# Loading the gate stage's input one chunk earlier, in two halves

## The diff under test

The load of a chunk's `localre` is issued as two DMAs, of four of the eight feature groups each. The loads of chunk 0 are issued ahead of the loop; within the loop, chunk c issues those of chunk c+1 ahead of its own loads of `xres`. `localre` had two buffers before and has two after. The stream has four semaphores in place of two, and the first gate matmul waits for both halves.

```diff
-        st_loc = self.new_stream("lre", 2)
+        st_loc = self.new_stream("lre", 4)
...
+        def emit_loc_load(c2):
+            lsl2 = c2 % 2
+            wl = [self.tk_locsp]
+            if loc_rel[lsl2] is not None:
+                wl.append(loc_rel[lsl2])
+            a = st_loc.dma(P, "sy", localre[:, lsl2, 0:4, :],
+                           d["local_sp"][:, 0:4, c2 * 512:(c2 + 1) * 512],
+                           waits=wl)
+            b = st_loc.dma(P, "sy", localre[:, lsl2, 4:8, :],
+                           d["local_sp"][:, 4:8, c2 * 512:(c2 + 1) * 512],
+                           waits=wl)
+            return [a, b]
+
+        loc_toks = {0: emit_loc_load(0)}
         for c in range(NCH):
             lsl = c % 2
-            wl = [self.tk_locsp]
-            if loc_rel[lsl] is not None:
-                wl.append(loc_rel[lsl])
-            ld_loc = st_loc.dma(P, "sy", localre[:, lsl],
-                                d["local_sp"][:, :, c * 512:(c + 1) * 512],
-                                waits=wl)
+            ld_loc = loc_toks[c]
+            if c + 1 < NCH:
+                loc_toks[c + 1] = emit_loc_load(c + 1)
...
-                w = list(w) + [(se, rem_se), ld_loc, self.tk_gec]
+                w = list(w) + [(se, rem_se), self.tk_gec] + ld_loc
```

## The program it belongs to

```python
local  = _local_attention(heads(q), heads(k), heads(v))      # 16 heads of 64
lattn  = softmax(rq @ rk.T / 8 + lat_mask)                   # 64 latent tokens
remote = (lattn @ rv) @ rout_w + rout_b
gate   = sigmoid(local @ gl_w + remote_h @ gr_w)
mixed  = gate * local + (1.0 - gate) * remote_h
x      = _layernorm(x + mixed @ out_w + out_b)
x      = _layernorm(x + ffn(x))      # gate_w, up_w, down_w: 16 experts; shared_*_w: shared expert
```

## Where the time went without the edit

| what | value |
|---|---|
| time, median of 2 runs | 2747.17 us (2745.43 to 2748.9) |
| profiled execution, its time | 2743.81 us |
| its span, slowest core (core 3) | 2742.3 us |
| spans of the 8 cores | 2706.5 to 2742.3 us |
| PE / DVE / ACT / POOL busy | 63% / 30% / 25% / 7% of the span |
| phase 1's chunk work on core 3 | about 709 to 1066 us of the span |
| PE, DVE, ACT, POOL busy from 1066 to 1300 us | 2.74, 9.17, 13.09, 30.66 us of 234 |
| granted TensorE clock from 700 to 1066 us | 0.65 |

### Its profile

How to read it: one execution, slowest core, us unless ns; L and a number is a source line. 1 busy time by engine, 2 the same in 40 slices (tenths; PEclk the granted TensorE clock), 3 DMA queues, 4 the chain that set the end, 5 groups by cost and what they waited for, 6 DMA issues and landing times. The chain is left out here.

```text
span 2742.3 us, 33802 instructions; the slowest of 8 cores (2706.5 to 2742.3 us)
## 1 busy us (share of the span) xinstructions
PE 1721.6 (63%) x11368; PEld 1056.4 (39%) x11368; DVE 814.3 (30%) x2083; ACT 678.9 (25%) x1821; POOL 201.8 (7%) x329
## 2 busy tenths in 40 slices
PE   0858577585345443000239779779788892887886
PEld 0423233332111111000127557557566562655654
DVE  0172644627354433001222222222222220222222
ACT  1254453635312220002611111111111110222222
POOL 1100100000001111111000001000000000000000
PEclk9957768685566566555569889899898896998998
DMA  9644553423786777556744655646546536122112
GB/s 169 110 67 66 70 85 54 65 52 55 129 171 156 164 180 153 137 129 162 221 153 156 210 174 169 201 165 191 188 155 215 167 118 230 54 78 85 55 62 77
DMA packets 185656, 363.18 MB, mean 132 GB/s; under 512 B 30272, under 2 KB 89984, under 8 KB 183952
## 3 DMA queue, kind: packets, MB, share of 16 engines
q0 software_dynamic: 94048, 182.90, 32.9%
q1 hardware_dynamic: 91440, 178.11, 19.4%
HBM read 367.69 MB, written 79.69 MB: 163 GB/s over the span
## 5 line engine op out<-in xcount | busy, mean ns | idle before, releaser
L1481 PE MATMUL ps_u<-y1s,uwb 128*128 128x256 bf16 x2048 | 257.6, 281 | 120.3 <-DMA uwb<-uwbf_sp 120.3
L1481 PEld LDWEIGHTS ps_u<-y1s,uwb 128*128 128x128 bf16 x2048 | 205.6, 101 | 151.3 <-issue 122.3
L1523 DVE TENSOR_TENSOR h_sb<-sg_sb,ps_u 128x512 bf16<-128x512 bf16 x128 | 88.1, 688 | 588.9 <-PE ps_u L1481 588.9
L1464 PE MATMUL ps_g<-y1s,gw_sb 128*128 128x256 bf16 x2048 | 250.6, 277 | 10.3 <-DMA y1s<-y1fm_sp 10.3
L1504 PE MATMUL ps_rt<-dwb,hwst 128*128 128x512 bf16 x1024 | 241.9, 379 | 0.8
L1652 PE MATMUL ps_g<-y1s,sgw 128*128 128x256 bf16 x1024 | 143.5, 287 | 109.5 <-ACT sgs L1668 58.9
L1464 PEld LDWEIGHTS ps_g<-y1s,gw_sb 128*128 128x128 bf16 x2048 | 192.2, 99 | 49.5 <-issue 12.2
L1170 PE MATMUL ps_b<-ident,y1bf 128*128 128x128 bf16 x128 | 16.2, 306 | 270.6 <-ACT y1bf L1150 223.5
L1454 ACT COPY wb_sb<-ps_wb 128x256 f32<-128x256 f32 x128 | 47.7, 372 | 534.2 <-PE ps_wb L1446 534.2
L1652 PEld LDWEIGHTS ps_g<-y1s,sgw 128*128 128x128 bf16 x1024 | 104.2, 102 | 129.3 <-issue 111.7
L1661 PE MATMUL ps_u<-y1s,suw 128*128 128x256 bf16 x1024 | 139.1, 281 | 0.0
(11 more groups left out here) (182 smaller groups left out, 2150.0 us busy)
## 6 DMA issues: line engine op xcount, KB each, us to landing
dwb<-dwbf_sp POOLq DMA_DIRECT2D x128, 512.0 KB, 4.6
uwb<-uwbf_sp SPq DMA_DIRECT2D x128, 512.0 KB, 4.6
ring<-x_all POOLq DMA_DIRECT2D x64, 512.0 KB, 9.2
xres<-x_own SPq DMA_DIRECT2D x16, 512.0 KB, 16.6
gw_sb<-gate_w POOLq DMA_DIRECT2D x4, 2048.0 KB, 40.7
stg<-down_w POOLq DMA_DIRECT2D x16, 512.0 KB, 6.7
y_sp<-y0b SPq DMA_DIRECT2D x16, 512.0 KB, 6.3
dwbf_sp<-stg POOLq DMA_DIRECT2D x16, 512.0 KB, 3.1
```

Source lines behind the costliest of these rows:

```text
L1464: e.matmul(ps_g[:, mh * 256:(mh + 1) * 256], self.gw_sb[:, e_i, cc, mh * 128:(mh + 1) * 128], y1s[:, sl, cc, :], start=(cc == 0), stop=(cc ...
L1481: e.matmul(ps_u[su2][:, mh * 256:(mh + 1) * 256], uwb[:, su, cc, mh * 128:(mh + 1) * 128], y1s[:, sl, cc, :], start=(cc == 0), stop=(cc == ...
L1523: P.op("ve", lambda e, sgsl=sgsl, su2=su2: e.tensor_tensor(out=h_sb[:], in0=sg_sb[:, sgsl, :], in1=ps_u[su2][:], op=OP.mult), waits=[(se, ...
```

## Measured

About level: a run takes 0.38% less time than it did.

The changed kernel is faster by 0.38%: the ratio of its time to that of the kernel before is 0.9962, with a 95% interval of 0.9949 to 0.9976. The medians are 2740.59 us (18 runs) and 2750.09 us (17 runs). Measured again beside other kernels, the same change gave 0.9972 (0.9955 to 0.9990).

A forecast was written before the change was run, and what follows sets the result against it. GpSimd's weight-conversion chain was taken to end phase 1, with localre loads already hidden. Saving 3.4 us at the last chunk and losing 3.4 us at the first summed to about 0 us: 2747 us, range 2737 to 2758 us.

The forecast's parts named there:

- Two limits around the change: Phase 1: localre loads already hidden, 0 us of wait to remove; GpSimd's conversion chain ends 209 us after the chunk loop.
- no change: Whole kernel: 2747 us predicted, with chance 0.97 of a time within 2%.
- The step that failed: DMA traffic met by GpSimd's conversion chain: only way to the time; bytes unchanged, four more issues of about 0.57 us.
- The sum: Conversion chain in phase 1: -3.4 us at the last chunk, +3.4 us at the first, about 0 us.
- The term for the moved bytes: Bursts beside the conversion loads: 3 MB costs about 10 us, so localre's 1 MB some 3.4 us, moved from last to first.
- The rival to the slower side: Block's start: doubled burst delays gate weights by three shares, nothing won back at the end; about +10 us, 2757 us.
- The opposite rival: Conversion chain: the first burst is absorbed, leaving a gain of 3.4 us.

## Looking back

### Why the prediction was nearly right, and what it missed

Two limits around the change were read rightly. The loads of `localre` were already hidden: issued some 48 us ahead of their first reader and landed after at most 16.6 us, so that an earlier issue removes no wait. And the chunk loop doesn't end the phase: GpSimd's chain of weight conversions issues its last store about 209 us after the loop's last result, before the change and after it. The forecast of 2747 us lay 6 us above the measured median of 2740.59 us, which is within its range of 2737 to 2758 us. But it said "no change", and the kernel is faster by 0.38% (0.24 to 0.51%), clear of noise. Some of the nearness is luck: the forecast stood on two executions of the kernel before, 2747.17 us in the median, and over 17 that kernel took 2750.09 us. The gain that was missed is about 10 us, not 6.

**The main cause of the measured gain is the halving of the 1 MB loads, not their earlier issue.** With the loads halved and issued where they had been, the kernel took 0.9972 (0.9957 to 0.9986) of the time before; with four quarters, 0.9968 (0.9951 to 0.9985); with the whole change, 0.9962 (0.9949 to 0.9976) and, measured a second time, 0.9972 (0.9955 to 0.9990). With the earlier issue alone it took 1.0004 (0.9980 to 1.0028), and with nothing but the two more semaphores 0.9997 (0.9980 to 1.0013). A gain of up to 0.2% from the earlier issue isn't excluded by its interval.

**Where the halving acts.** It shortens the chain of weight conversions on GpSimd's queue that ends the phase. In three traced kernels with whole loads in the old order the chain is 557.7 us long in the mean, in three with cut loads 552.4 us: 5.3 us less. Some 2.4 us of that lie between the first and the fourth gate-weight load at the start of the phase (57.9 us against 55.5), another 1.2 us at the burst of loads of the last chunk (55.8 against 54.6). SyncE's own loads land sooner as well: the first chunk's 3 MB were in 16.2 us after the first issue with cut loads and 19.2 us after it with whole ones (three kernels each). So the cut doesn't serve one queue at the other's expense; the same bytes arrive sooner on both. The timed mean of the eight cores fell by 7.7 us with halves and 8.4 us with quarters; the 2 to 3 us beyond the chain are not located in any trace, and are hardly more than the error.

**The step that failed** is the premise that the change can reach the time only by where its bytes fall, with four more DMAs counted as 0.57 us of issue each on an engine with slack. The issues show no cost: with twelve more, in quarters, the kernel was still faster. But how the same bytes are cut into DMAs has a price of its own: beside one load of 1 MB in rows of 1 KB the other queue's loads took 1 to 3 us longer than beside the same bytes in two or four loads, and the load itself and the `xres` loads behind it landed later too. The sum had no term for it.

**The term for the moved bytes** was right in kind and a little small. The prediction put 1 MB in a burst, the loads issued at a chunk's start, at 3.4 us, gone from the last burst and back at the first. With three of the four loads left out, the chain was 13.3 us shorter, 4.4 us for each MB. With the loads cut in either order, the earlier issue made the last burst 3.2 us shorter (54.6 to 51.4 us, means of three and two kernels) and delayed the first conversion store by 5.9 us (76.7 to 82.6); in a kernel that differs from the change only by one load more at the last chunk, it was 3.3 us. The chain as a whole was 552.4 us without the earlier issue and 553.7 us with it. So the two do cancel within what one trace of each kernel can tell, as forecast.

**The rival to the slower side**, that the doubled burst at the start would delay the gate weights by three such shares, about 10 us, did not come true. With whole loads issued earlier, the first conversion store came 5.3 us later than before, in an unusually long execution (2764.7 us), with halves 1.0 and 3.3 us later in two executions. The opposite rival, a gain of 3.4 us with the first burst absorbed, lies nearer to the measured time but isn't what happened: the first burst was not absorbed, and the gain came from the cut.

**Why the cut matters is not settled.** It isn't the size alone: with the four `xres` loads of 512 KB, whose rows are of 4 KB, joined into one of 2 MB, the time was 1.0000 (0.9983 to 1.0017) of that before. It may be the number of rows that one DMA brings, or the direction of the cut; with the load cut along the partitions the traced chain was as short as with the other cuts (552.0 us), but the time was 0.9990 (0.9969 to 1.0011), which fits either. The Trainium skill, "DMA: Bandwidth & Descriptors", section "Queues, rings and completion order", states that a DMA engine takes turns between its queues a whole packet at a time, and that a packet holds several descriptors, up to 64; a load cut in two could then give the other queue its turn sooner. No reading of the traces here shows the turns, and a change of turns alone would give one queue what it takes from the other, while here the loads of both landed sooner; so this reading doesn't explain by itself what was measured. The same page, section "Rules for kernel authors", advises against two transfers to disjoint partition halves, because they share the same engines. The timed ratio of the partition halves is in line with that, but the one trace is not: the first 1 MB landed 8.8 us after its first issue where whole it took 10.8 us (mean of three kernels), and with the cut by feature groups, which gained 0.28% of the time, 8.0 us.

### What to carry to other kernels

Before a load is issued earlier, look for its wait; if it has none, ask whose bytes run beside it, and follow the chain that ends the phase, on whatever queue that is. Bytes that are off the critical path still cost there (here 4.4 us of the chain for 1 MB), and moving them inside the same phase gives back at one end what it saves at the other. Cutting a large load of short rows (here 1 MB in rows of 1 KB) in two is worth one try where another queue is critical; test the parts of a combined change by themselves, since here the part with the plausible reason gave no gain that can be told and the incidental one did.

### What the runs showed of the hardware

- A load of 1 MB in rows of 1 KB, issued from one queue, went with a span of the gate-weight loads of another queue 2.4 us longer than beside the same bytes in two or four DMAs (57.9 against 55.5 us, three kernels each), and a further cut from halves to quarters gave nothing that can be told (0.9972 and 0.9968).
- The cut loads gained too: from the first issue to the last landing the phase's first 3 MB on SyncE's queue took 16.2 us with cut loads and 19.2 us with whole ones (three kernels each, one execution of each).
- Joining four loads of 512 KB with rows of 4 KB into one of 2 MB changed nothing (1.0000, 0.9983 to 1.0017).
- Bytes that no engine waits for cost time on another queue: with three loads of 1 MB left out, the conversion chain was 13.3 us shorter and the mean of the cores' spans 18.3 us, although TensorE, VectorE and ScalarE were nearly idle for 200 us later in the same phase (2.74, 9.17 and 13.09 us busy of 234). A 1 MB load that nobody reads made the stretch it fell into some 3 us longer (54.2 against 50.8 and 52.0 us).
